# A GRU graph network on one core: the final state turned by DMA transposes instead of by TensorE, and x loaded a second time

## The diff under test

The last layer now also splits its state into hT_hi (ScalarE) and hT_lo (VectorE), in all items but the very last. Four DMA transposes a graph turn the parts into fin_hi and fin_lo. x is loaded by DMA straight into x_out, in place of ScalarE's copy from x_in. VectorE adds fin_hi and then fin_lo onto x_out, in four operations, where it made two additions out of PSUM. For the last graph of all, TensorE still turns the state. The additions of the first graph of the last pair move into the last item, between its halves.

```diff
+            def turn_fin(p, m):
+
+                for j in range(DC):
+                    sp.wait_ge(h_hi_ready, halves(p, ITEMS - 2 + m, j))
+                    sp.dma_start_transpose(fin_hi[m][:, j, :, :], hT_hi[m][1][:, j, :]).then_inc(fin_turned[m], 16)
+                    sp.wait_ge(h_lo_ready, halves(p, ITEMS - 2 + m, j))
+                    sp.dma_start_transpose(fin_lo[m][:, j, :, :], hT_lo[m][1][:, j, :]).then_inc(fin_turned[m], 16)
+
+            def load_xo(p, m, first):
...
             def pair(p, first=False, last=False):
                 turn_h0(p, 1, first)
+                if not first:
+                    turn_fin(p - 1, 1)
...
-                        sp.wait_ge(x_copied, graphs(p, m))
+                        sp.wait_ge(ln_centered, graphs(p, m))
                         load_x(p + 1, m)
+                    load_xo(p, m, first)
                     turn_h(p, 2 + m)
                 if not last:
                     turn_h0(p + 1, 0)
+                turn_fin(p, 0)
...
-            def copy_x(p, m, first):
-                act.wait_ge(x_loaded[m], loads(p))
-                if not first:
-                    act.wait_ge(stored[m], loads(p - 1))
-                act.activation(x_out[m][:, :, :], x_in[m][:, :, :], ACT.Copy).then_inc(x_copied, 1)
...
-                if l < LAYERS - 1:
+                if q < ITEMS - 1 or not last:
                     act.wait_ge(h_new, halves(p, q, j))
+                    if l == 0 and not first:
+                        act.wait_ge(fin_turned[m], fin_turns(p - 1))
                     act.activation(hT_hi[m][(l + 1) % 2][:, j, :], hT[m][:, j, :], ACT.Copy,
                                    scale=H_SCALE).then_inc(h_hi_ready, 1)
...
+                dve.wait_ge(xo_loaded[m], loads(p))
+                dve.wait_ge(fin_turned[m], fin_turns(p))
+                for fin, done in ((fin_hi[m], out_hi_added), (fin_lo[m], out_added)):
+                    if fin is fin_lo[m]:
+                        dve.wait_ge(out_hi_added, DC * graphs(p, m))
+                    for d in range(DC):
+                        part = x_out[m][:, :, d * P:(d + 1) * P]
+                        dve.scalar_tensor_tensor(out=part, in0=fin[:, d, :, :], scalar=1.0 / H_SCALE, in1=part,
+                                                 op0=ALU.mult, op1=ALU.add).then_inc(done, 1)
...
                 update(p, q, 0)
-                if l < LAYERS - 1:
+                if q < ITEMS - 1 or not last:
                     update_lo(p, q, 0)
+                else:
+                    add_out(p, 0)
...
                 update(p, q, 1)
-                if l < LAYERS - 1:
+                if q < ITEMS - 1 or not last:
                     update_lo(p, q, 1)
...
-                if q < 2 and not first:
-
-                    if m == 1:
-                        pe.wait_ge(out_added, 2 * graphs(p - 1, 0))
-                    pe.wait_ge(h_new, halves(p - 1, ITEMS - 2 + m, DC - 1))
-                    turn_out(m)
...
-            pe.wait_ge(h_new, halves(PAIRS - 1, ITEMS - 2, DC - 1))
-            turn_out(0)
             pe.wait_ge(h_new, halves(PAIRS - 1, ITEMS - 1, DC - 1))
-            pe.wait_ge(out_added, 2 * graphs(PAIRS - 1, 0))
             turn_out(1)
```

More of the change, by code:

```diff
@@ L51, in gnn_kernel @@
     ITEMS = 2 * LAYERS
-    SPLITS = ITEMS - 2
     WCOLS = GATES // 2
@@ L100, in gnn_kernel @@
         x_out = [sb(f"x_out{m}", [P, SC, D], F32) for m in range(2)]
+        fin_hi = [sb(f"fin_hi{m}", [P, DC, SC, P], F16) for m in range(2)]
+        fin_lo = [sb(f"fin_lo{m}", [P, DC, SC, P], F16) for m in range(2)]
         nat_hi = [sb(f"nat_hi{m}", [P, DC, SC, P], F16) for m in range(2)]
@@ L158, in gnn_kernel @@
         stored = [sem(f"stored{m}") for m in range(2)]
-        x_copied = sem("x_copied")
+        xo_loaded = [sem(f"xo_loaded{m}") for m in range(2)]
         mask_ready = sem("mask_ready")
@@ L171, in gnn_kernel @@
         out_turned = sem("out_turned")
+        out_hi_added = sem("out_hi_added")
         out_added = sem("out_added")
         turned = [sem(f"turned{m}") for m in range(2)]
+        fin_turned = [sem(f"fin_turned{m}") for m in range(2)]
         agg_ready = sem("agg_ready")
@@ L205, in halves, with fin_turns @@
             return DC * ITEMS * p + (DC * q + j + 1)
-        def splits(p, q, j):
-            return DC * SPLITS * p + (DC * q + j + 1)
+        def fin_turns(p):
+            return 16 * 2 * DC * (p + 1)
         def turns(p, l):
@@ L255, in turn_h @@
                 for j in range(DC):
-                    sp.wait_ge(h_hi_ready, splits(p, q, j))
+                    sp.wait_ge(h_hi_ready, halves(p, q, j))
                     sp.dma_start_transpose(nat_hi[m][:, j, :, :],
                                            hT_hi[m][(l + 1) % 2][:, j, :]).then_inc(turned[m], 16)
-                    sp.wait_ge(h_lo_ready, splits(p, q, j))
+                    sp.wait_ge(h_lo_ready, halves(p, q, j))
                     sp.dma_start_transpose(nat_lo[m][:, j, :, :],
                                            hT_lo[m][(l + 1) % 2][:, j, :]).then_inc(turned[m], 16)
+            def turn_fin(p, m):
[6 more added lines that the diff above has]
+                if not first:
+                    sp.wait_ge(stored[m], loads(p - 1))
+                sp.dma_start(x_out[m][:, :, :], graph(x, p, m)).then_inc(xo_loaded[m], 16)
             def pair(p, first=False, last=False):
                 turn_h0(p, 1, first)
+                if not first:
+                    turn_fin(p - 1, 1)
                 if not last:
@@ L346, in ln_hi, with gates @@
                 act.activation(nat_hi[m][:, :, :, :].rearrange("p d c i -> p (d c i)"), ln_y[m][:, :, :, :].rearrange("p d c i -> p (d c i)"), ACT.Relu).then_inc(ln_hi_ready, 1)
-            def copy_x(p, m, first):
-                act.wait_ge(x_loaded[m], loads(p))
-                if not first:
-                    act.wait_ge(stored[m], loads(p - 1))
-                act.activation(x_out[m][:, :, :], x_in[m][:, :, :], ACT.Copy).then_inc(x_copied, 1)
-            def gates(p, q, j):
+            def gates(p, q, j, first, last):
                 l, m = q // 2, q % 2
@@ L376, in item @@
                                    scale=AGG_SCALE / H_SCALE).then_inc(agg_hi_ready, 1)
-                if 2 <= q < 4:
-                    copy_x(p, m, first)
-                gates(p, q, 0)
+                gates(p, q, 0, first, last)
                 if first and q + 1 < LAYERS:
@@ L383, in item @@
                                    scale=wx_scale[:, 0:1]).then_inc(wx_hi_ready, 1)
-                gates(p, q, 1)
+                gates(p, q, 1, first, last)
                 if q >= ITEMS - 2 and not last:
@@ L471, in add_out, with add_turned @@
             def add_out(p, m):
+                dve.wait_ge(xo_loaded[m], loads(p))
[7 more added lines that the diff above has]
+                                                 op0=ALU.mult, op1=ALU.add).then_inc(done, 1)
+            def add_turned(p, m):
+                dve.wait_ge(xo_loaded[m], loads(p))
                 for i in range(2):
-                    dve.wait_ge(out_turned, 2 * graphs(p, m) + (i - 1))
+                    dve.wait_ge(out_turned, i + 1)
                     part = x_out[m][:, i * SC // 2:(i + 1) * SC // 2, :].rearrange("p c f -> p (c f)")
@@ L506, in update_lo @@
                 l, m = q // 2, q % 2
-                dve.wait_ge(h_hi_ready, splits(p, q, j))
+                dve.wait_ge(h_hi_ready, halves(p, q, j))
                 dve.scalar_tensor_tensor(out=hT_lo[m][(l + 1) % 2][:, j, :], in0=hT[m][:, j, :], scalar=H_SCALE,
@@ L643, in _ @@
             pair(PAIRS - 1, last=True)
-            for m in range(2):
-                add_out(PAIRS - 1, m)
+            add_turned(PAIRS - 1, 1)
         @block.tensor
```

## The program it belongs to

```python
# x: 32 graphs x 512 nodes x 256 features, adj: 32 x 512 x 512
h = relu(layernorm(x))            # hT_* at the start of a graph
A = (adj != 0)
for i in range(3):
    m = h @ weight[i]
    aggr = einsum('bst,bsd->btd', A, m)
    gi = aggr @ w_ih.T + b_ih;  gh = h @ w_hh.T + b_hh
    r = sigmoid(i_r + h_r);  z = sigmoid(i_z + h_z)
    n = tanh(i_n + r * h_n)
    h = (1 - z) * n + z * h
out = x + h
```

## The kernel as it stood

| what | value |
|---|---|
| median of 3 runs | 1893.22 us (1893.15 to 1893.42) |
| profiled execution, its time | 1892.86 us |
| its span in the trace | 1891.1 us |
| TensorE matmul busy | 1874.5 us, 99% |
| VectorE busy | 1141.0 us, 60% |
| ScalarE busy | 694.4 us, 37% |
| DMA, share of 16 engines | 24.7% |
| chain that ended last | TensorE 97%, issue 1%, VectorE 1% |
| TensorE's granted clock | 0.998 |

### One profiled run, no edit

How to read it: one execution, slowest core, us unless ns; L and a number is a source line. 1 busy time by engine, 2 the same in 40 slices (tenths; PEclk the granted TensorE clock), 3 DMA queues, 4 the chain that set the end, 5 groups by cost and what they waited for, 6 DMA issues and landing times.

```text
span 1891.1 us, 22872 instructions
## 1 busy us (share of the span) xinstructions
PE 1874.5 (99%) x8792; PEld 869.6 (46%) x8792; DVE 1141.0 (60%) x1908; ACT 694.4 (37%) x978; POOL 64.0 (3%) x43
## 2 busy tenths in 40 slices
PE   7999999999999999999999999999999999999998
PEld 4444444444444444444444444444444444444444
DVE  5656575665756566565665655657566565655654
ACT  3433333333333333433333333333333333333342
POOL 1000000000000000000000000000000000000000
PEclk9999999999999999999999999999999999999999
DMA  4213232131321413213132221323213132141210
GB/s 146 80 37 95 51 84 61 22 104 40 89 55 22 111 33 100 50 38 94 40 89 55 71 57 39 94 50 83 60 24 100 44 86 58 22 111 33 56 29 28
DMA packets 259478, 120.14 MB, mean 64 GB/s; under 512 B 208768, under 2 KB 242816, under 8 KB 259456
## 3 DMA queue, kind: packets, MB, share of 16 engines
q1 hardware_dynamic: 259456, 119.85, 24.7%
HBM read 52.70 MB, written 16.78 MB: 37 GB/s over the span
## 4 chain that ended last, share of the span: by engine, by line
PE 97%; issue 1%; DVE 1%; DMA 0%; POOL 0%; ACT 0%; SPq 0%; DVEq 0%; POOLq 0%
PE agg_ps L701 9%; PE agg_ps L699 9%; PE r_ps L675 4%; PE z_ps L677 4%; PE in_ps L677 4%; PE r_ps L677 4%; PE z_ps L676 4%; PE r_ps L676 4%; PE in_ps L676 4%; PE in_ps L675 4%; PE z_ps L675 4%; PE r_ps L667 4%; PE z_ps L667 4%; PE hn_ps L667 4%; PE z_ps L666 4%; PE hn_ps L666 4%
## 5 line engine op out<-in xcount | busy, mean ns | idle before, releaser
L482 DVE SCALAR_TENSOR_TENSOR pre_sb<-hn_ps,bhn,r_sb 128x512 f32<-128x512 f32 x192 | 144.1, 751 | 326.5 <-ACT r_sb L357 324.3
L357 ACT ACTIVATE r_sb<-r_ps,bsum,gate_unscale 128x512 f32<-128x512 f32 x192 | 148.2, 772 | 445.7 <-PE r_ps L677 445.7
L361 ACT ACTIVATE n_sb<-pre_sb,bih_sb,gate_unscale 128x512 f32<-128x512 f32 x192 | 156.1, 813 | 382.4 <-DVE pre_sb L486 382.4
L699 PE MATMUL agg_ps<-mask,nat_hi 128*128 128x512 f16 x768 | 291.1, 379 | 1.3 <-ACT prod_sb L396 1.3
L701 PE MATMUL agg_ps<-mask,nat_lo 128*128 128x512 f16 x768 | 291.1, 379 | 0.0
L501 DVE TENSOR_TENSOR dif_sb<-z_sb,dif_sb 128x512 f32<-128x512 f32 x192 | 132.9, 692 | 86.5 <-ACT z_sb L364 72.8
L364 ACT ACTIVATE z_sb<-z_ps,bsum,gate_unscale 128x512 f32<-128x512 f32 x192 | 146.9, 765 | 67.3 <-PE z_ps L677 67.3
L368 ACT ACTIVATE hT_hi<-hT 128x512 f16<-128x512 f32 x128 | 80.6, 630 | 201.3 <-DVE hT L503 201.3
L486 DVE TENSOR_TENSOR pre_sb<-in_ps,pre_sb 128x512 f32<-128x512 f32 x192 | 132.8, 692 | 24.2 <-PE in_ps L677 7.8
L665 PE MATMUL hn_ps<-hT_hi,wh_hi 128*128 128x512 f16 x384 | 145.5, 379 | 1.9 <-issue 1.9
L675 PE MATMUL r_ps<-agg_hi,wx_hi 128*128 128x512 f16 x384 | 145.5, 379 | 0.4 <-DVE agg_lo L517 0.4
(11 more groups left out here) (100 smaller groups left out, 2679.8 us busy)
## 6 DMA issues: line engine op xcount, KB each, us to landing
adj_in<-adj SPq DMA_DIRECT2D x32, 1024.0 KB, 7.3
x_in<-x SPq DMA_DIRECT2D x32, 512.0 KB, 3.9
out<-x_out SPq DMA_DIRECT2D x32, 512.0 KB, 2.9
nat_hi<-hT_hi SPq DMA_TRANSPOSE x128, 2.4
nat_lo<-hT_lo SPq DMA_TRANSPOSE x128, 2.5
w_sb<-w_t SPq DMA_DIRECT2D x3, 256.0 KB, 4.8
wih_sb<-wih_t SPq DMA_DIRECT2D x2, 384.0 KB, 4.6
whh_sb<-whh_t SPq DMA_DIRECT2D x1, 768.0 KB, 7.5
```

The source lines that it names most:

```text
L357: act.activation(r_sb[:, j, :], r_ps[:, :], ACT.Sigmoid, bias=bsum[:, j:j + 1], scale=gate_unscale[:, 0:1]).then_inc(r_sig, 1)
L361: act.activation(n_sb[:, j, :], pre_sb[:, j, :], ACT.Tanh, bias=bih_sb[:, 2 * DC + j:2 * DC + j + 1], scale=gate_unscale[:, 0:1]).then_inc ...
L482: dve.scalar_tensor_tensor(out=pre_sb[:, j, :], in0=hn_ps[:, :], scalar=bhn[:, j:j + 1], in1=r_sb[:, j, :], op0=ALU.add, op1=ALU.mult).the ...
L699: pe.matmul(agg_ps[j][:, :], nat_hi[m][:, j, c, :], mask[m][:, c, :], start=c == 0, stop=False)
```

## Timing with the edit

About level: a run takes 0.46% more time than it did.

The changed kernel takes 1901.85 us (median of 5 runs, 1900.95 to 1902.1); the kernel before took 1893.22 us beside it (5 runs, 1892.17 to 1893.58). The ratio is 1.0046, with a 95% interval from 1.0034 to 1.0059: slower by 8.6 us.

A forecast was written before the change was run, and what follows sets the result against it. The prediction took TensorE to bound the kernel: 1893.2 us, less 27 for removed transposes, plus 36 for 30 new waits, gave 1902 us. It put 8 in 10 between 1892 and 1909.

The forecast's parts named there:

- TensorE bounds the kernel: Whole kernel: TensorE busy for 99% of the span, chain of waits 97% on it; its queue and new waits count.
- 31 groups of eight transposes: TensorE's queue: 31 of 32 groups taken away, 0.88 us each, 27 us; the end gains next to nothing beyond.
- The first half's split: VectorE, last layer: idles 0.69 us for the cast, spends 0.69 on hT_lo; second state moves from 245.99 to near 247.4.
- The second half's cast and nat_hi: ScalarE: cast about 0.65 us before nat_hi's 1.04; agg_lo ends at 251.4, so TensorE waits about 1.2 us.
- The boundary into the next pair: As tight, since its transposes ahead of agg go; two boundaries in each of 15 pairs make 30 waits, 36 us.
- The DMA transposes, the second load and the four additions: These, with the copy ScalarE loses, fall where there is slack, an item or more ahead of their use.
- The sum: Whole kernel: 1893.2 - 27 + 36 = 1902 us; chance of slower by over 0.2%: 0.77.
- The way to the other side: Delays overlap, waits under 0.9 us each or vanish, down to 1866 us possible; faster by over 0.2% had chance 0.13.

## Looking back

### Why the prediction was right

The main cause: in the last layer ScalarE's cast and VectorE's hT_lo were put into two items that also carry the layer norm of the next pair. In the kernel before, VectorE had agg_lo, the low part of the aggregate, ready 2.08 us before TensorE needed it at the boundary of items 4 and 5. The new work lengthens the chain to agg_lo by 3.13 us, and TensorE stops for 1.19 us at two boundaries in each of 15 pairs (items 4 to 5, and item 5 to the next pair): 36.3 us in all, against 27 us gained. With hT_lo of the first half moved behind the mask, into VectorE's own wait for rstd, and nothing else changed, the stops vanish and the kernel takes 1865.5 us in place of 1901.9.

- TensorE bounds the kernel, so its removed work counts in full. Forecast: 31 groups of eight transposes at 0.88 us, 27 us. Right: with the transposes gone and no split in the last layer, the time was 27.0 us below the kernel before (1865.33 against 1892.35).
- The first half's split delays all of VectorE's queue behind it by the idle for the cast and its own length, 0.69 and 0.69 us. Right: the second half's state came 1.40 us later against TensorE, and with the first half's hT_lo moved, agg_lo came 1.40 us earlier again.
- The second half's cast and nat_hi come behind each other on ScalarE, then nat_lo and agg_lo on VectorE. Forecast: 3.1 to 3.3 us in all against 2.1 of slack, a stop of 1.2 us. Measured: 3.13 us, and 1.19 us (1.56 us at one of the 30, at the first pair's end). With nat_hi put ahead of the cast, the stop was 0.85 us and the time 1891.1 us, so the place of nat_hi behind the cast counts as it was summed.
- The boundary into the next pair was forecast to be as tight, as the transposes ahead of it go. Right: both stops are 1.19 us. With the split added to the kernel before, transposes kept, the second stop is only 0.32 us and the time 1915.6 us. So removing the transposes gave 0.88 us at this boundary and lost 0.87 of it to a longer wait at once; the gain at the next one, into item 1 of the next pair, where TensorE waits for nothing, stayed. Once the split was there, all 31 groups together were worth only about 14 us (1915.6 against 1901.85), half of their 27.
- The DMA transposes, the second load and the four additions were taken to fall where there is slack. Right: DMA's share rises from 24.7 to 31.8% and VectorE has 82 us more, and with hT_lo moved behind the mask every one of these transfers and operations is still there, at 1865.5 us.
- The sum, 1893.2 - 27 + 36 = 1902 us, met 1901.85, and by its terms as well: they measured 27.0 and 36.3 us. The way to the other side that was named, delays that overlap so that the stops vanish and 1866 us is left, did not happen by itself; one move of an operation made it happen, at 1865.5 us.

The Trainium skill, VectorE: DVE Perf Modes (Rules for kernel authors), says to turn a 128x128 block on TensorE if a result in PSUM will do, and by DMA otherwise. That rule would leave the transposes where the kernel before has them. The runs decide otherwise for this kernel: TensorE is the bound, a group of eight held its queue for 0.88 us, the DMA transposes held up nothing, and the time fell by 27 us once the split was placed well.

That a group of eight transposes costs 0.88 us could be read only from starts; the length given for it is 1.04 us. Perfetto Trace Analysis in the Trainium skill (Tensor Engine Instruction) says that the end of a matmul in the profile is an estimate. The trace is in keeping with it: 379 ns are given for a matmul whose successor starts 215 ns later. By the same 0.16 us a stop reads 1.03 us in the brackets and is 1.19 us by the starts, and 30 stops read 31.4 us and cost 36.3. It also makes TensorE's busy time fall by 22 us only, where 27 us of transposes went.

### What to carry to other kernels

Work that is taken off the busiest engine and put on one with 40% idle time is free only if it fits the slack of the place where it is put: follow that engine's queue in order to the next thing the busiest engine needs, add the idle for the other engine's part (0.69 us here, as much as the operation itself), and compare with the slack (2.08 us). An operation that nobody waits for soon can go into a wait that its engine has anyway, as hT_lo did into the 0.90 us for rstd. Short work at the head of the bounding engine's item, like eight transposes, also hides the wait behind it, so its removal can be worth nothing at one boundary and all of its length at another.

### What the runs showed that was not expected

- The chain that ended last puts 86% of the span of the changed kernel under "issue" and 10% under TensorE, although TensorE is busy for 97%. For the kernel before it said TensorE, 97%. The two other kernels with the stops have 86% under "issue" as well, the two without them 97 and 98% under TensorE. So this view can lose the cause when short stops repeat; the table of TensorE's waits had it in one line.
- The four additions took VectorE's slack at the head of a pair. With hT_lo in the gap, the timeline of VectorE there has no idle between them and the next gate, which before had waited 2.35 us for ScalarE (at 272.58):

```profile
266.57 1.28 DVE L495 SCALAR_TENSOR_TENSOR x_out<-fin_hi,x_out 128x512 f32<-128x512 f16 x2
267.88 1.29 DVE L495 SCALAR_TENSOR_TENSOR x_out<-fin_lo,x_out 128x512 f32<-128x512 f16 x2
269.10 1.22 DVE L483 TENSOR_TENSOR hT<-hT_hi,hT_lo 128x1024 f32<-128x1024 f16 x1
270.23 0.74 DVE L510 SCALAR_TENSOR_TENSOR pre_sb<-hn_ps,bhn,r_sb 128x512 f32<-128x512 f32 x1
```

  TensorE doesn't wait for it. Whether it would with one more operation there wasn't tried.
- A DMA transpose holds the issuing queue for long, 1.2 to 1.3 us each here, and 2.47 us for one that stands behind an adjacency load and a store; the timeline of SyncE in the changed kernel:

```profile
278.27 1.26 SPq L272 DMA_TRANSPOSE fin_lo<-hT_lo  x1
279.58 1.13 SPq L235 DMA_DIRECT2D adj_in<-adj  x2
280.75 0.51 SPq L242 DMA_DIRECT2D out<-x_out  x1
281.90 2.47 SPq L260 DMA_TRANSPOSE nat_hi<-hT_hi  x1
```

  The four new ones moved the next adjacency load about 5 us back in the queue. Here nothing waits for it; whether the 2.47 us come from the transfers ahead wasn't tried.
